# Two cross-attention layers on one core: layer 1's keys padded to 384 columns, its second score operand on 128 rows, four row scores in one run, fills by DMA

### What does this kernel compute?

```python
# layer 0
q = layer_norm(x, gamma, beta) @ quant(Wq).T + bq          # 112 x 256, 16 heads of 16
k, v = context @ quant(Wk).T + bk, context @ quant(Wv).T + bv   # 375 x 256
probs = softmax(einsum('bqhd,bkhd->bhqk', q, k) * 16 ** -0.5)
x = x + (einsum('bhqk,bkhd->bqhd', probs, v) @ quant(Wo).T + bo)
# layer 1
q = (x * rsqrt(mean(x ** 2) + 1e-6) * norm_w) @ wq         # 112 x 1024, 16 heads of 64
k, v = context @ wk, context @ wv                          # 375 x 1024
attn = softmax(einsum('bhqd,bhkd->bhqk', q, k))
out = x + einsum('bhqk,bhkd->bqhd', attn, v) @ wo
```

### What does the change do?

K0, KR, kh0, kl0, KA and KB get 384 columns instead of 375; the nine new columns are filled once. The scores use chunks of 128 keys throughout; the exponentials and what follows still read 119 rows of the last one. KB and qB are used on 128 rows instead of 65, the 63 new rows being zero. Heads 8 to 11 of layer 1 get their row scores as the other heads do, 64 rows each on half of the array (high part of the queries with high part of the keys), in one run of four, and `row1` goes. The two rows of 1024 in K0 and KB, so far written by GpSimd, are written by DMA from a small tile that VectorE fills. In the first turn the layer 0 queries of the next batch are split after layer 0's outputs.

```diff
+    SPAD = 3 * P
+        plain = sb("plain", [P, SPAD], F16)
-        K0 = sb("K0", [P, 8, S], F16)
+        K0 = sb("K0", [P, 8, SPAD], F16)
 ...
-        KA = sb("KA", [P, H, S], F16)
-        KB = sb("KB", [P, H, S], F16)
+        KA = sb("KA", [P, H, SPAD], F16)
+        KB = sb("KB", [P, H, SPAD], F16)
 ...
-        QUADS = 8
+        QUADS = 12
+        ROWS1 = tuple(range(8)) + (10, 11, 8, 9) + tuple(range(12, H))
 ...
+            sp.wait_ge(plain_ok, 1)
+            sp.dma_start(K0[96:97, :, :], plain[0:1, :].unsqueeze(1).to_broadcast([1, 8, SPAD])).then_inc(k0_row, 16)
 ...
+                if b is None:
+                    rest = slice(65, P)
+                    sp.dma_start(KB[rest, :, :], plain[rest, :].unsqueeze(1).to_broadcast([P - 65, H, SPAD])
+                                 ).then_inc(kb_fill, 16)
+                    sp.dma_start(KB[64:65, :, :], plain[0:1, :].unsqueeze(1).to_broadcast([1, H, SPAD])
+                                 ).then_inc(kb_fill, 16)
+                    sp.dma_start(qB[rest, :, :], plain[rest, 0:T].unsqueeze(1).to_broadcast([P - 65, H, T])
+                                 ).then_inc(kb_fill, 16)
 ...
             def rows1(heads, b):
-                pe.wait_ge(qh1_ready, b * 2 + 1 + heads[0] // 8)
-                taken(pe, f"K1.{heads[-1] // 2}", b)
-                if heads[0] > 0:
-                    pe.wait_ge(max_done[1], b * H + heads[0])
+                pe.wait_ge(qh1_ready, b * 2 + 1 + min(heads) // 8)
+                taken(pe, f"K1.{max(heads) // 2}", b)
+                if min(heads) > 0:
+                    pe.wait_ge(max_done[1], b * H + min(heads))
 ...
-            def row1(h, b):
-
-                pe.wait_ge(qA1_in, b * 64 + 64)
-                pe.wait_ge(k_lo[1], b * H + h + 1)
-                pe.wait_ge(max_done[1], b * H + (h - 3 if h < QUADS + 2 else h - 1))
-                pe.matmul(row_bank(h % 2), qA[:, h, :], KA[:, h, :], start=True, stop=True).then_inc(max_full[1], 1)
 ...
             def scores(layer, u, b, after0=False):
                 g, c = u // 3, u % 3
-                at, rows = CH[c]
+                keys = slice(P * c, P * c + P)
 ...
-                        mm = pe.matmul(sps[0:rows, u % 2, 2 * T * i:2 * T * i + 2 * T], K0[0:97, 2 * g + i, at:at + rows],
+                        mm = pe.matmul(sps[:, u % 2, 2 * T * i:2 * T * i + 2 * T], K0[0:97, 2 * g + i, keys],
                                        q0[0:97, 2 * g + i, :, :], start=True, stop=True)
 ...
-                        o = sps[0:rows, u % 2, T * i:T * i + T]
-                        pe.matmul(o, KA[:, h, at:at + rows], qA[:, h, :], start=True, stop=False)
-                        mm = pe.matmul(o, KB[0:65, h, at:at + rows], qB[0:65, h, :], start=False, stop=True)
+                        o = sps[:, u % 2, T * i:T * i + T]
+                        pe.matmul(o, KA[:, h, keys], qA[:, h, :], start=True, stop=False)
+                        mm = pe.matmul(o, KB[:, h, keys], qB[:, h, :], start=False, stop=True)
 ...
+                            pe.wait_ge(kb_fill, 48)
 ...
-                    row1(8, n)
-                    row1(9, n)
                     key_tile1(7, n, parity)
-                    row1(10, n)
-                    value_tile1(2, n, parity, (0,))
-                    row1(11, n)
-                    value_tile1(2, n, parity, (1,))
+                    rows1(ROWS1[8:12], n)
+                    value_tile1(2, n, parity)
 ...
-                        pe.wait_ge(max_done[1], n * H + QUADS)
+                        pe.wait_ge(max_done[1], n * H + 10)
 ...
             def row_max(layer, i, b):
-                    at, bank = i, row_bank(i % 4 if i < QUADS else i % 2)
+                    at = ROWS1[i]
+                    bank = row_bank(at % 4 if i < QUADS else at % 2)
 ...
+            step(nc.vector.memset(plain[:], 0.0))
+            nc.vector.memset(plain[0:1, :], MROW).then_inc(plain_ok, 1)
 ...
+            for tile in (kh0, kl0, KA):
+                fill(tile[:, :, S:SPAD], 0.0)
-            fill(K0[96:97, :, :], MROW)
-            fill(KB[64:65, :, :], MROW)
```

More of the change, by code:

```diff
@@ L130, in build @@
         k32 = [sb("k32_0", [P, 2, S], F32), sb("k32_1", [P, 4, S], F32)]
-        K0 = sb("K0", [P, 8, S], F16)
+        K0 = sb("K0", [P, 8, SPAD], F16)
         q0 = sb("q0", [P, 8, 2, T], F16)
-        KR = sb("KR", [P, KT, S], F16)
+        KR = sb("KR", [P, KT, SPAD], F16)
         QR = sb("QR", [P, KT, 2, T], F16)
-        kh0 = sb("kh0", [P, KT, S], F16)
-        kl0 = sb("kl0", [P, KT, S], F16)
-        KA = sb("KA", [P, H, S], F16)
-        KB = sb("KB", [P, H, S], F16)
+        kh0 = sb("kh0", [P, KT, SPAD], F16)
+        kl0 = sb("kl0", [P, KT, SPAD], F16)
+        KA = sb("KA", [P, H, SPAD], F16)
+        KB = sb("KB", [P, H, SPAD], F16)
         qA = sb("qA", [P, H, T], F16)
@@ L185, in build @@
         setup_fill = sem("setup_fill")
+        plain_ok = sem("plain_ok")
+        k0_row = sem("k0_row")
+        kb_fill = sem("kb_fill")
         w_sum = sem("w_sum")
@@ L532, in rows0 @@
                         r = slice(32 * q, 32 * q + 32)
-                        pe.matmul(row_bank(q), QR[r, t, head, :], KR[r, t, :], start=True, stop=True,
+                        pe.matmul(row_bank(q), QR[r, t, head, :], KR[r, t, 0:S], start=True, stop=True,
                                   tile_position=(32 * q, 0)).then_inc(max_full[0], 1)
             def rows1(heads, b):
-                pe.wait_ge(qh1_ready, b * 2 + 1 + heads[0] // 8)
-                taken(pe, f"K1.{heads[-1] // 2}", b)
-                if heads[0] > 0:
-                    pe.wait_ge(max_done[1], b * H + heads[0])
+                pe.wait_ge(qh1_ready, b * 2 + 1 + min(heads) // 8)
+                taken(pe, f"K1.{max(heads) // 2}", b)
+                if min(heads) > 0:
+                    pe.wait_ge(max_done[1], b * H + min(heads))
                 elif b < LAST:
@@ L545, in rows1 @@
                     r = slice(64 * (h % 2), 64 * (h % 2) + 64)
-                    pe.matmul(row_bank(h % 4 if h < QUADS else h % 2), qh1[r, h // 8, h % 8 // 2, :], KA[r, h, :],
+                    pe.matmul(row_bank(h % 4 if h < QUADS else h % 2), qh1[r, h // 8, h % 8 // 2, :], KA[r, h, 0:S],
                               start=True, stop=True, tile_position=(64 * (h % 2), 0)).then_inc(max_full[1], 1)
-            def row1(h, b):
-                pe.wait_ge(qA1_in, b * 64 + 64)
-                pe.wait_ge(k_lo[1], b * H + h + 1)
-                pe.wait_ge(max_done[1], b * H + (h - 3 if h < QUADS + 2 else h - 1))
-                pe.matmul(row_bank(h % 2), qA[:, h, :], KA[:, h, :], start=True, stop=True).then_inc(max_full[1], 1)
             def transpose_max1(b):
@@ L818, in _ @@
             pe.wait_ge(setup_fill, 1)
+            pe.wait_ge(k0_row, 16)
             pe.wait_ge(q0_in, 48)
@@ L848, in key_tile @@
                         r = slice(64 * half, 64 * half + 64)
-                        nc.scalar.activation(KA[r, 2 * t + half, :], bank[r, 0:S], ACT.Copy)
+                        nc.scalar.activation(KA[r, 2 * t + half, 0:S], bank[r, 0:S], ACT.Copy)
                 nc.scalar.activation(slot, bank[:, 0:S], ACT.Identity, scale=scale, bias=bias
@@ L1051, in key_tile0 @@
                 taken(dve, f"K0.{t}", b)
-                nc.vector.tensor_copy(kh0[:, t, :], k32[0][:, t, :]).then_inc(k0_hi, 1)
+                nc.vector.tensor_copy(kh0[:, t, 0:S], k32[0][:, t, :]).then_inc(k0_hi, 1)
             def statistics(layer, nb, parity=0):
@@ L1245, in body @@
                     normalise0(1, n)
-                if m is not None:
+                if b is not None and m is not None:
                     queries0_hi(m)
@@ L1250, in body @@
                     output0_hi(1, n)
+                if b is None:
+                    queries0_hi(m)
                 if m is not None:
@@ L1342, in key_tile0 @@
                 pool.wait_ge(k0_hi, n + 1)
-                lo_part(kl0[:, t, :], k32[0][:, t, :], kh0[:, t, :], k_lo[0], n + 1)
+                lo_part(kl0[:, t, 0:S], k32[0][:, t, :], kh0[:, t, 0:S], k_lo[0], n + 1)
             def key_tile1(t, b):
@@ L1349, in key_tile1 @@
                 slot = k32[1][:, t % 4, :]
-                lo_part(KA[64:P, 2 * t, :], slot[0:64, :], KA[0:64, 2 * t, :], k_lo[1], n * 2 + 1)
-                lo_part(KA[0:64, 2 * t + 1, :], slot[64:P, :], KA[64:P, 2 * t + 1, :], k_lo[1], n * 2 + 2)
+                lo_part(KA[64:P, 2 * t, 0:S], slot[0:64, :], KA[0:64, 2 * t, 0:S], k_lo[1], n * 2 + 1)
+                lo_part(KA[0:64, 2 * t + 1, 0:S], slot[64:P, :], KA[64:P, 2 * t + 1, 0:S], k_lo[1], n * 2 + 2)
             def x_lo(layer, nb):
@@ L1392, in body @@
                     split_ctx_lo(m, 1 - parity)
-                    queries0_lo(m)
+                    if b is not None:
+                        queries0_lo(m)
                 if n is not None:
@@ L1396, in body @@
                     output0_lo(1, n)
+                if b is None:
+                    queries0_lo(m)
```

(1 more changed line is left out.)

### Where does the old version spend its time?

The page is one execution under the profiler, slowest core; times in us unless marked ns, Lnnn a source line. Parts: engine busy times, 40 slices in busy tenths (PEclk is TensorE's granted clock), DMA queues, the critical chain, the costliest instruction groups (busy, mean ns, idle before and its releaser), DMA issues.

```text
span 1582.1 us, 50835 instructions
## 1 busy us (share of the span) xinstructions
PE 1532.4 (97%) x20676; PEld 1110.2 (70%) x20676; DVE 1034.9 (65%) x2657; ACT 1118.6 (71%) x2501; POOL 936.9 (59%) x1035
## 2 busy tenths in 40 slices
PE   3799999999999999999999999999999999999998
PEld 2477667777667777667777667777767777767766
DVE  7676666666666666666666666666666666666642
ACT  3577767777767777767777767777776777776773
POOL 5266666655656655656655656655656655656542
PEclk9799999999999999999999999999999999999998
DMA  5432342332333332343332333333233333233211
GB/s 129 119 66 50 71 78 58 77 69 53 69 77 61 73 68 61 61 77 64 71 68 63 59 77 68 67 69 66 56 77 72 62 68 70 53 76 75 47 36 27
DMA packets 164742, 107.02 MB, mean 68 GB/s; under 512 B 80688, under 2 KB 163744, under 8 KB 164512
## 3 DMA queue, kind: packets, MB, share of 16 engines
q1 hardware_dynamic: 164512, 103.79, 32.3%
HBM read 21.32 MB, written 3.67 MB: 16 GB/s over the span
## 4 chain that ended last, share of the span: by engine, by line
PE 93%; DVE 3%; issue 1%; ACT 1%; DMA 1%; POOL 0%; POOLq 0%; ACTq 0%; DVEq 0%
PE proj L493 16%; PE proj L507 15%; PE ops L608 12%; PE proj L643 6%; PE sps L584 6%; PE sps L585 5%; PE ops L601 5%; PE sps L579 5%; PE proj L519 5%; PE mps L533 2%; PE mps L441 2%; PE mps L546 2%; PE proj L458 2%; PE proj L629 2%; PE mps L554 2%; PE ops L458 1%
## 5 line engine op out<-in xcount | busy, mean ns | idle before, releaser
L1332 POOL TENSOR_TENSOR KA<-k,KA 64x375 f16<-64x375 f32 x512 | 474.4, 927 | 347.1 <-ACT k L850 319.5
L907 ACT ACTIVATE prob<-sps 128x448 f32<-128x448 f32 (+1 forms) x768 | 396.5, 539 | 136.3 <-PE sps L585 73.1
L1117 DVE TENSOR_REDUCE mx<-mps 112x1 f32<-112x375 f32 x640 | 323.2, 542 | 195.7 <-PE mps L546 128.4
L849 ACT ACTIVATE KA<-proj 64x375 f16<-64x375 f32 x512 | 243.8, 476 | 159.5 <-PE proj L493 156.4
L584 PE MATMUL sps<-qA,KA 128*128 128x112 f16 (+1 forms) x1536 | 203.1, 217 | 2.8 <-DMA qB<-mT 2.0
L585 PE MATMUL sps<-qB,KB 65*128 65x112 f16 (+1 forms) x1536 | 202.0, 216 | 0.0
L608 PE MATMUL ops<-V,prob 128*64 128x65 f32 (+3 forms) x6144 | 201.5, 222 | 0.0
L608 PEld LDWEIGHTS ops<-V,prob 128*64 128x64 f32 (+3 forms) x6144 | 188.1, 131 | 12.9 <-issue 6.3
L1117 DVE TENSOR_REDUCE mx<-sps 112x1 f32<-112x375 f32 x384 | 190.4, 537 | 0.0
L584 PEld LDWEIGHTS sps<-qA,KA 128*128 128x128 f16 (+1 forms) x1536 | 160.7, 111 | 33.8 <-issue 8.1
L493 PE MATMUL proj<-ctxh,wh 128*128 128x375 f16 x512 | 167.1, 326 | 0.5 <-ACT k L850 0.5
(11 more groups left out here) (134 smaller groups left out, 3161.7 us busy)
## 6 DMA issues: line engine op xcount, KB each, us to landing
KB<-KA SPq DMA_DIRECT2D x64, 375.0 KB, 6.2
qA<-qh SPq DMA_DIRECT2D x128, 112.0 KB, 2.5
ctx<-in_ctxT SPq DMA_DIRECT2D x32, 375.0 KB, 5.6
K<-kh SPq DMA_DIRECT2D x64, 187.5 KB, 4.9
q<-qh SPq DMA_DIRECT2D x64, 112.0 KB, 2.9
KR<-kh SPq DMA_DIRECT2D x128, 46.9 KB, 2.0
K<-kl SPq DMA_DIRECT2D x32, 187.5 KB, 4.9
x<-in_x SPq DMA_DIRECT2D x32, 112.0 KB, 2.2
```

The costliest lines, as they stand in the source:

```text
L849: nc.scalar.activation(KA[r, 2 * t + half, :], bank[r, 0:S], ACT.Copy)
L907: nc.scalar.activation(prob[0:rows, u % NPROB, :], sps[0:rows, u % 2, 0:G], ACT.Exp, scale=SCALE1 if layer else SCALE0).then_inc(exp_done[ ...
L1117: nc.vector.tensor_reduce(mx[layer][0:T, at:at + 1], bank, AX.X, ALU.max).then_inc(max_done[layer], 1)
L1332: nc.gpsimd.tensor_tensor(out, a, hi, ALU.subtract).then_inc(done, 1)
```

### How long did it take before?

| what | value |
|---|---|
| time, median of 3 runs (lowest to highest) | 1579.4 us (1579.34 to 1583.06) |
| the profiled execution: time, span, mean granted TensorE clock | 1583.86 us, 1582.1 us, 0.989 of full |
| busy: TensorE matmuls, ScalarE, VectorE, GpSimd | 97%, 71%, 65%, 59% |
| chain that ended last: TensorE, VectorE | 93%, 3% of the span |
| scores of layer 1, KA matmuls (L584) and KB matmuls (L585) | 1,536 each, 203.1 and 202.0 us busy |
| one row maximum on VectorE (L1117, from mps), mean | 542 ns |
| DMA traffic, fullest of 40 slices (the first) | 129 GB/s |

### What happened to the run time?

Change in run time: -1.8%.

| | before | after |
|---|---|---|
| time, median (lowest to highest), us | 1581.01 (1579.34 to 1583.06) | 1552.45 (1551.51 to 1553.54) |
| profiled execution: span, us | 1582.1 | 1551.8 |
| mean granted TensorE clock | 0.989 | 0.988 |

The ratio of the times is 0.9819, with a 95% interval of 0.9802 to 0.9836: 28.6 us faster, about 1.8%. These four runs a side include a fresh run of the kernel before, so its median stands a little above the 1579.4 us given first.

What follows compares the result with a forecast made beforehand. The prediction took TensorE to bound the kernel (busy 97% of the span). Scores 11 us plus row scores 6 us gave 17 us, so 1562 us, within 1552 to 1574, with chance 0.88 of faster by over 0.3%.

Steps and rivals of the forecast that it cites:

- That TensorE's time comes off the end: Whole kernel: time taken out of TensorE's own sequence shortens the run, unless a neighbour becomes the new wait.
- The scores: Layer 1's score matmuls: full-shape operands take the query projection's pace, gaining 7.1 + 7.6 = 14.7 us, counted as 11 us.
- The row scores of heads 8 to 11: Layer 1: four heads in side-by-side pairs take 0.45 us instead of 0.64, 0.19 us in each of 32 batches, 6 us.
- The way to a slower kernel: Run of four waits for VectorE's maxima, two per batch at 542 ns: costs 35 us, about 1597 us; slower's chance 0.05.
- The fills at the start: GpSimd's fills stand in the start, where other engines set the pace; removing them was counted as nothing.
- The DMAs in place of the fills: At the start, about 1 MB moved once, some 8 us at 129 GB/s, needed a batch later; counted as nothing.

### Why was the prediction right in direction, and where it missed the size?

The kernel took 1552.45 us instead of 1581.01, where 1562 us were forecast, within 1552 to 1574. The time lies 0.45 us inside the fast end of that range: 28.6 us were gained where 17 were counted. **The main cause is TensorE's own sequence: with the same number of matmuls, a turn of the loop (one batch) fell from 47.27 to 46.62 us, which over 32 batches is 21 us of the 28.6; scores with full 128 x 128 stationary operands (0.41 us a turn), and four row scores in one run instead of one by one (0.27 us), make up that part. Some 4 to 5 us more came from the start, where a GpSimd fill had held up VectorE.**

*That TensorE's time comes off the end* held. It was busy for 97% of the span before and after, and no neighbour took over as a whole: VectorE and ScalarE stand at 66% and 72%. In one place a turn a neighbour took a little: TensorE's wait for VectorE's next normalised input, in front of its transposition, grew from 0.35 to 0.39 us, 1.3 us over the batches.

*The scores* were counted with 11 us of a possible 14.7, all in layer 1. Layer 1's took 5.31 us a batch before and 4.93 after, 12 us in all. That the two numbers are close is in part luck, since two errors cancel. The 14.7 us came from single runs of matmuls read to 10 ns, 55.7 and 52.5 ns each; over 28 turns eight matmuls that stand between projections took 436 ns with 119 columns and 413 ns with 128, 54.5 and 51.6 ns each from one start to the next. And nothing was kept back by alternating operands and accumulating pairs, for which the forecast took 14.7 down to 11: after the change eight take 393 ns, 49.1 each, the same as layer 0's query projection. Layer 0's scores, whose last key chunk was padded too, were in no term: two slots a turn fell by 38 ns each, 2.4 us, of which the longer wait for VectorE took back 1.3.

Two separate costs went. With the last key chunk cut to 119 columns again, and all else as changed, weight loads of that chunk went from 98 to 136 ns, eight matmuls from 393 to 440 ns, and the kernel lost 7.7 us. Over the kernels before and after, 16-bit loads of 128 columns are listed with 97 to 101 ns, those of 119 with 132 to 138, and those of 112, on 128 rows, with 129 to 134. The Trainium skill, page "TensorE: Matmul & The Clock Gate", section "Weight-path perf modes — Fast Weight Load (FWL) and DoubleRow", says that the fast weight load is on when there are 128 weights and the type is not float32; the trace agrees, with 98 against 136 ns. With the second operand on 65 rows again, eight matmuls went from 393 to 413 ns and the kernel lost 8.7 us, although its weight loads stayed at 98 ns; what in the alternation of 65 and 128 rows costs those 2.5 ns a matmul was not settled. The Trainium skill, same page, section "LDWEIGHTS (loading the stationary operand)", has a load cost by columns and not by rows; the 98 ns at either row count agree with it. The two costs do not add: eight matmuls with 119 columns took 0.44 us with 65 rows and with 128. A row pitch that breaks the alignment, 770 bytes instead of 768, left 393 ns as they were.

*The row scores of heads 8 to 11* were counted with 6 us, from the operands alone: two heads on the full array in 0.32 us against four on half arrays in 0.45, 0.19 us a batch. For the operands this was right: from one matmul's start to the next, the row scores gave 0.20 us a batch. The term was too small by a wait. The forecast looked at heads 8 and 9, which follow each other behind other work; head 10 came 0.15 us late, held by VectorE's maximum of head 8, where the run of four comes 0.09 us late, and the gaps behind key projections shrank by 0.07 us. That makes 8.5 us in all. With those heads one by one again the changed kernel lost 10.8 us (10.9 by the length of a turn); the 2 to 3 us above 8.5 are TensorE's wait for VectorE's next normalised input, which grew to 0.48 us there and was 0.35 us before the change, so they are no part of the 28.6.

*The way to a slower kernel*, that the run of four waits for the eight maxima ahead of it, did not come about: they were ready at 776.78 us, and the run started at 777.33.

*The fills at the start* were counted with nothing, because they stand on GpSimd while other engines set the pace. **This is the step that failed.** Nobody waited for the fill, but the engine that set the pace did not run beside it: VectorE's threshold operation, 128 x 2 numbers from SBUF to SBUF, lasted 4.42 us before and 0.17 us after, and ended with GpSimd's fill of one row (5.09 us). With a fill of the same length put back into a tile that nobody reads, the operation lasted 4.34 us again, layer 0's maxima were transposed 4.1 us later, and the kernel lost 5.4 us. In the same trace an operation that read PSUM, beside the same fill, took 0.16 us. The Trainium skill, page "SBUF — State Buffer", section "Who interferes with whom", has VectorE in a two-port mode and GpSimd share a pair of ports, which the one that comes first keeps for its whole instruction while the other stands still; the trace agrees, with the 4.42 us beside a fill that had started 0.69 us earlier, and no run here shows the mode itself. The trace before the change already held it: TensorE's value projection at 24.80 us had stood 6.26 us waiting for VectorE's weights. It held a second case, too: GpSimd's fill of K0's row (2.59 us) stood beside two casts of VectorE that took 1.91 us together, where the first of them takes 0.36 us after the change.

*The DMAs in place of the fills*, about 1 MB, cost nothing that shows: the distance from the first transposition of layer 0's maxima to the second, in which they run, fell from 40.19 to 39.43 us. The later split of layer 0's queries falls into the same stretch and was not tried alone.

*The rest.* The profiled executions differ by 30.3 us and the medians by 28.6. At the end of the profiled execution before, TensorE's granted clock averaged 0.91, 0.75 and 0.86 over the last three stretches of 10, 10 and 12 us; after, it fell only in the last one of 10 us, to 0.83. If TensorE set the pace there, before lost an estimated 5.1 us to the lower level of 1.2 GHz and after 1.7 us, by those rows, which is 3.4 us of the 4.5 us gained behind the last turn; in the stretch in which the clock first fell TensorE was busy for 7.64 of 10 us before, and for 7.26 of 10 us after. How much of this the medians hold is not shown, and it is not put down to the change. The parts put back one at a time add up to 7.7 + 8.7 + 10.8 + 5.4 = 32.6 us, more than 28.6. Two overlaps are known: the 65 rows cost nothing in the four of twelve runs of eight that had 119 columns before, about 2.6 us, and the wait for VectorE that only single row scores in the changed kernel bring, 2 to 3 us. Besides, each part is uncertain by about 4 us.

### What carries over to other kernels?

Where short matmuls follow each other on a full TensorE, look at the shape of the stationary operand: padding it to 128 columns with unused numbers and to 128 rows with zeros cost nothing that shows here and took 10% off a matmul's slot (54.5 to 49 ns) for the key chunk that had 119 columns and 5% (51.6 to 49 ns) for the others, which had 128 columns and only lacked rows. Read a slot from the starts in the timeline, gaps included, and for every kind of neighbour, not for the best one.

A fill on GpSimd, however few partitions it has, is not free because nobody waits for it: look for operations of VectorE that last far longer than their size while it runs, as the 4.42 us for two numbers per partition here.

A part that is put back alone can cost more than it had gained, as with the row scores here (10.8 us against 8.5): check in the trace of the kernel before whether the wait that appears was there.

### What did the runs show that was not expected?

One partition of 6,000 half-precision numbers takes GpSimd 5.09 us to fill and one of 3,000 takes 2.59 us, while 128 partitions of 768 float32 numbers take 0.74 us: in these rows its time goes by the numbers per partition. VectorE stood for 4.42 us of the 5.09.

A second operand of 65 rows, alternating with one of 128, slowed a run of eight matmuls from 393 to 413 ns, with equal weight loads (98 ns). Multiplying 63 rows of zeros was cheaper here than leaving them out.
